# Three dense groups of a graph layer moved from the second stage behind the last step, with other cuts for the early scatters

## The diff under test

Stage B gets 16 dense groups in place of 19, and the post part 10 in place of 7; every group of C, the softmax and D has a number lower by three. The cuts of the early scatters become 105, 112, 112 and 120 partitions from steps 0, 16, 28 and 41 on (before: 108, 112, 112, 120 from 0, 12, 28, 37), and the first part of the late rows has 2432 rows, 19 tiles, in place of 2048, 16 tiles; the second part stays at 896 rows, 7 tiles. The late tiles lie in other buffers.

```diff
-LEVELS = ((0, 108, 123), (12, 112, 123), (28, 112, 124), (37, 120, 124))
-LATE_N = (2048, 896)
+LEVELS = ((0, 105, 123), (16, 112, 123), (28, 112, 124), (41, 120, 124))
+LATE_N = (2432, 896)
...
-    A_N, B_N, G_N, S_N = 17, 19, 2, 5
+    A_N, B_N, G_N, S_N = 17, 16, 2, 5
...
-    assert D_DENSE < NV and POST_N == 7
+    assert D_DENSE < NV and POST_N == 10
...
         def late_buf(k, c):
 
-            return ring[:, c, :] if k == 0 else e_t[:, c, :]
+            return node[:, c, :] if k == 1 else ring[:, c, :] if c < 4 else e_t[:, c - 4, :]
```

More of the change, by code:

```diff
@@ L84, in build @@
         at = [at[k] + (late_parts[-1][2][k + 1] - late_parts[-1][2][k]) * (v1 - v0) * ST for k in range(2)]
-    assert at == [LATE_N[0], sum(LATE_N)] and all(n == t * LP for n, t in zip(LATE_N, LT)) and LT[0] <= 4 * ST and LT[1] <= 2 * ST
+    assert at == [LATE_N[0], sum(LATE_N)] and all(n == t * LP for n, t in zip(LATE_N, LT)) and LT[0] <= 6 * ST and LT[1] <= 2 * ST
     EDGES_LAST = E - (P - 1) * T
```

## What the kernel has to compute

```python
def reference(x, src, dst, W_msg, b_msg, W_upd, b_upd, W, att_src, att_dst):
    # layer 0: messages of the edges are summed at dst, then an update of every row
    messages = concat([x[src], x[dst]], -1) @ W_msg + b_msg
    agg = segment_sum(messages, dst, num_segments=N)
    x = layernorm(x + concat([x, agg], -1) @ W_upd + b_upd)
    # layer 1: attention over the edges of a row and its self loop
    ei = concat([edge_index, self_loops]);  src, dst = ei
    h = (x @ W.T).reshape(n, H, HD)
    alpha = leaky_relu(sum(h * att_src, -1)[src] + sum(h * att_dst, -1)[dst], 0.2)
    e = exp(alpha - segment_max(alpha, dst)[dst]);  e = e / segment_sum(e, dst)[dst]
    out = segment_sum(h[src] * (e[:, :, None] + 1.0), dst)
    return layernorm(x + out.reshape(n, -1))
```

## Baseline

| What | Value |
|---|---|
| Median of three runs | 1214.46 us (1214.12 to 1216.52) |
| Profiled execution: its own time, its span | 1212.48 us, 1210.8 us |
| Busy: PE, DVE, ACT, POOL | 1066.3, 955.9, 813.4, 791.0 us |
| Stage B, first to last product with the degrees (DVE) | 288.40 to 554.41 us |
| GpSimd's scatters of the steps of D, 196 | 190.3 us busy, 971 ns mean |
| Issue to landing of a dense store, median | 2.9 us |

### One profiled run, no edit

How to read it: one execution, slowest core, us unless ns; L and a number is a source line. 1 busy time by engine, 2 the same in 40 slices (tenths; PEclk the granted TensorE clock), 3 DMA queues, 4 the chain that set the end, 5 groups by cost and what they waited for, 6 DMA issues and landing times.

```text
span 1210.8 us, 24806 instructions
## 1 busy us (share of the span) xinstructions
PE 1066.3 (88%) x6666; PEld 847.5 (70%) x6666; DVE 955.9 (79%) x3619; ACT 813.4 (67%) x3392; POOL 791.0 (65%) x834
## 2 busy tenths in 40 slices
PE   2899999998999999997899999999689999999960
PEld 1888888887888888886777777777455555555540
DVE  6577778777888888886888888886888988888850
ACT  0455555554776776765788888889657778777760
POOL 6677777775667666632777777772025777667775
PEclk9999999999999999999999999999889999999995
DMA  2366656654777777766677777776459999999750
GB/s 81 102 171 173 171 166 160 177 163 126 237 227 236 227 238 230 229 211 202 199 219 238 227 227 235 227 218 207 157 167 299 286 283 282 286 279 288 230 179 31
DMA packets 191165, 250.89 MB, mean 207 GB/s; under 512 B 29267, under 2 KB 99553, under 8 KB 191028
## 3 DMA queue, kind: packets, MB, share of 16 engines
q1 hardware_dynamic: 164308, 210.22, 54.9%
q0 software_dynamic: 26720, 39.10, 13.3%
HBM read 144.30 MB, written 117.91 MB: 217 GB/s over the span
## 4 chain that ended last, share of the span: by engine, by line
DVE 30%; PE 28%; ACT 20%; issue 13%; POOL 5%; DMA 2%; SPq 0%; DVEq 0%; POOLq 0%; ACTq 0%
ACT squares L1118 10%; PE bank L878 8%; ACT squares_e L1118 4%; PE bank L864 3%; DVE rows L1885 3%; DVE delta L1600 3%; DVE rows L1875 3%; DVE out_st L1460 2%; DVE x_t L1439 2%; ACT root_z L1133 2%; ACT rows L1272 2%; PE bank L903 2%; PE bank L919 2%; PE bank L909 2%; POOL out L813 2%
## 5 line engine op out<-in xcount | busy, mean ns | idle before, releaser
L878 PE MATMUL bank<-w_yz,x_t 128*128 128x256 f32 x1568 | 404.9, 388 | 15.5 <-DVE out_st L1460 6.1
L1118 ACT ACTIVATE squares<-bank 128x256 bf16<-128x256 f32 (+1 forms) x784 | 290.1, 377 | 69.8 <-PE bank L880 69.3
L878 PEld LDWEIGHTS bank<-w_yz,x_t 128*128 128x128 f32 x1568 | 271.4, 193 | 68.7 <-issue 13.8
L764 POOL DMA_INDIRECT rows<-h_rows,q_i x196 | 196.8, 1004 | 94.1 <-issue 89.5
L799 POOL DMA_INDIRECT out<-rows,dst_inner x196 | 190.3, 971 | 92.1 <-issue 56.9
L721 POOL DMA_INDIRECT ring<-in_x,heads_all x196 | 187.1, 955 | 87.2 <-issue 49.0
L721 POOL DMA_INDIRECT ring<-in_x,src_i x196 | 185.6, 947 | 69.1 <-issue 64.4
L1460 DVE TENSOR_TENSOR out_st<-bank,s_z 128x256 f32<-128x256 f32 x382 | 162.1, 424 | 13.4 <-DVE s_z L1455 0.2
L1118 ACT ACTIVATION_READ_ACCUMULATOR squares<-bank 128x1 f32 (+1 forms) x784 | 157.6, 201 | 0.0
L1455 DVE RECIPROCAL s_z<-root_z 128x2 f32<-128x2 f32 x382 | 62.2, 163 | 97.5 <-ACT root_z L1133 92.4
L864 PEld LDWEIGHTS bank<-ident,x_in 128*128 128x128 f32 (+1 forms) x784 | 91.2, 142 | 66.3 <-issue 58.8
(11 more groups left out here) (310 smaller groups left out, 2165.9 us busy)
## 6 DMA issues: line engine op xcount, KB each, us to landing
x_in<-in_x SPq DMA_DIRECT2D x195, 256.0 KB
out<-out_st SPq DMA_DIRECT2D x195, 256.0 KB, 2.9
src_rows<-delta SPq DMA_DIRECT2D x49, 264.0 KB
rows<-src_rows SPq DMA_DIRECT2D x49, 264.0 KB
h_rows<-delta SPq DMA_DIRECT2D x49, 264.0 KB
node_rows<-node SPq DMA_DIRECT2D x49, 256.0 KB
ring<-node_rows SPq DMA_DIRECT2D x49, 256.0 KB, 4.2
sum_rows<-rows SPq DMA_DIRECT2D x49, 256.0 KB, 3.5
```

Source lines behind the costliest of these rows:

```text
L764: pool.indirect_dma_start(rows[:, t, :], None, h_rows.rearrange("p (t c) -> (p t) c", c=HA), bass.IndirectOffsetOnAxis(ap=q_i[:, t:t + 1], ...
L878: pe.matmul(bank[0:parts, b, j * 256:j * 256 + 256], x_t[:, k % 2, r:r + parts], w_yz[:, :], start=j == 0, stop=True, skip_group_check=True)
L1118: return nc.scalar.activation(squares_to, in_, ACT.Square, scale=float(D) ** -0.5, accum_out=out1)
```

## A guess before measuring

It took stage B as bound by a PE, ACT and DVE chain and the end by POOL's scatters. The sum −4.5 + 3.8 = −0.7 us from 1214.46 gave 1213.7 us, between 1211.3 and 1216.0 us.

## Timing with the edit

New time over old: 0.9972, so close to no change.

The changed kernel takes 1211.82 us, median of 20 runs (1209.12 to 1213.35); the kernel before, run as often, 1214.68 us (1212.70 to 1216.52). The medians differ by 2.9 us, where 0.7 us had been forecast. The ratio, taken over all the runs, is 0.9972 with a 95% interval of 0.9966 to 0.9978, that is 3.4 us less (2.7 to 4.1). The profiled execution of the change took 1211.86 us with a span of 1210.1 us; that of before, at 1212.48 us, was a quick one of its kind, so the two spans differ by 0.7 us only. The stages therefore have to be compared one by one, and over more traces than two.

What follows compares the result with a forecast made beforehand.

Steps and rivals of the forecast that it cites:

- three more late tiles: On POOL's path at the end, scatter follows scatter; each late tile costs 1.28 us, three cost 3.8 us.
- the forecast's range: Whole kernel: 1213.7 us expected, between 1211.3 and 1216.0 us.
- the 0.2% within which it was expected to stay: Whole kernel: chance 0.60 for within 0.2%, 0.25 for faster and 0.15 for slower by more.
- the size of a group in stage B: Stage B, PE, ACT and DVE chain: a dense group lengthens its step, costing 1.5 us; three fewer give about 4.5 us.
- The simple reading: Stage B: group's step against the plain step beside it, 2.0 us a group, 6 us in all; set aside.
- The dense groups behind the last step: At the end: three more end about 9.5 us later, stored by 1190; waiting tiles come at 1194, some 4 us slack.
- the opposite case: At the end: ten post groups at 4.7 us each make the last seven tiles wait, costing 2 to 3 us, 1216.5 us.

## Review

### Why the prediction was wrong

The medians fell by 2.9 us, and the forecast was 0.7 us, the difference of two larger terms: 4.5 us gained in stage B, 3.8 us paid for three more late tiles. The direction was right; the time lies in the forecast's range, but the change is clear of the 0.2% within which it was expected to stay.

**The main cause of the gain: three dense groups fewer in stage B, 5.7 us.** From its first to its last product with the degrees, stage B takes 266.8 us with 19 groups (mean of three traces, 266.6 to 267.1), 264.7 us with 18, 262.5 us with 17 and 261.1 us with 16 (two traces, 261.0 and 261.2), all with the same granted clock of 0.83 from 288 to 298 us. Moving the groups alone, with the old cuts and late tiles, made the kernel 7.2 us faster (interval 5.3 to 8.6 us). In the one trace of that kernel stage B took 259.8 us, 1.3 us less than the others with 16 groups, because the clock did not fall at its start: the first step took 4.59 us in place of 5.89 us. That part is the luck of an execution and not the change.

**The step that failed is the size of a group in stage B**, put at 1.5 us, 4.5 us for three, and measured at 1.9 us, 5.7 us for three. The mechanism was right, the size was off. It came from 3 × 11.37 − 2 × 16.31: three spans of two steps against two spans of three steps, as the old pattern showed them. Two things were wrong in it. The long span of 16.31 us was one that followed a short one; behind a long span it takes 16.20 us, as most spans do in the changed kernel, where all have three steps. And the difference of large multiples makes much of 0.11 us: with 16.20 the same sum gives 1.7 us a group, 5.1 us for three, and the long spans that stay lose their 0.11 us as well. Worked through the pattern of all 19 groups, eight short spans become five long ones and a plain step of 4.84 us (8 × 11.37 − 5 × 16.20 − 4.84 = 5.1 us), and seven long spans get 0.11 us shorter (0.8 us): 5.9 us, near the 5.7 us measured. The simple reading, the step with a group (6.7 us) less the step without (4.7 us), gave 2.0 us a group and 6 us in all; the prediction had set it aside, and it was nearer.

**The three late tiles cost what was forecast.** Forecast 3.8 us, 1.28 us each. The late part takes 31.8 to 32.6 us with 23 tiles (five traces, mean 32.1) and 35.4 to 36.3 us with 26 (three traces, mean 35.9): 3.8 us more. With the cuts and late tiles changed alone the kernel was 3.5 us slower (interval 2.1 to 4.9 us).

**What stood in no term: the stretch behind the last scatter is 0.8 us shorter.** It is 11.5 us in all five traces with 23 late tiles and 10.7 us in all three with 26. The traces show where: the last scatter has landed 2.2 us behind its start in both, and then comes a DRAIN instruction of GpSimd at the end of the program, not counted as busy in the views, which takes 8.73 us in each of the five and 8.00 us in each of the three. The late tiles' buffers are not what decides it, as the kernels with groups moved alone have the new buffers and 8.73 us. What sets the length of the DRAIN stays open; the early cuts and the number of late tiles changed together in every run.

**The dense groups behind the last step stayed off the path, as forecast.** About 4 us of slack were forecast; the last dense store was issued 6.5 us before the first tile that waits for all of them, and with the 2.9 us that a dense store takes to land that leaves 3.6 us. The price set on the opposite case, 2 to 3 us if the ten groups there took 4.7 us each in place of 3.16 us, does not follow from its own terms: ten times 1.54 us, less the 4 us of slack, is some 11 us. From the fifth on they came 3.3 us apart, so the case did not arise. With three late tiles fewer ahead of that wait the margin is gone: with the groups moved alone, that tile began 2.8 us behind the issue of the last store, after 0.58 us of idle time in place of 0.30 us. So the three extra late tiles bought 0.3 us at this wait, 1.0 us had the tile ahead not been slow, at a price of 3.8 us, and the old cuts with the moved groups are the faster kernel, 1207.5 us.

The sum with the measured terms: −5.7 + 3.8 − 0.8 = −2.7 us, against 2.9 us measured between the medians and 3.4 us by the ratio. What is left over is smaller than the differences between executions, above all those of stage C, 249.7 to 252.5 us. C follows the granted clock in its first 30 us: 249.7 to 250.9 us at 0.94, 251.2 us at 0.89, 252.1 to 252.5 us at 0.83. The three traces with 16 groups all have 0.94, but so has one of the three with 19 groups; whether the move makes this clock higher more often is not settled. Of the 7.2 us that the groups alone gained, 5.7 us are the groups in B; whether the rest is the clock at the start of B and C in each of its runs is not shown.

### What to carry to other kernels

Work that is dealt unevenly over the steps of a stage is best sized by the length of the whole stage, or by the step with it against the step without it; a difference of multiples of two spans magnifies a tenth of a microsecond, here 5.1 us in place of 4.5 us. Stage lengths are compared between traces whose granted clock is alike: one trace here had 1.3 us from the clock that looked like a gain of the change. When two terms of opposite sign nearly cancel, each needs a bound of its own before a sum of 0.7 us is believed. And where one change has a gain in an early stage and a price in the tail, running each half alone shows both: here −7.2 and +3.5 us, which also says that nearly all of the price was not needed.

### What the runs showed of the hardware

One late tile in each execution took longer than the 0.98 us of the others, 1.52 to 2.55 us, and always at the moment when the DVE, done with the dense groups, multiplied two SBUF tensors over 784 elements a partition (1.52 us). The rows of POOL and of the DVE, first in the kernel before, then in the changed one:

```profile
1177.82 1.81 POOL L813 DMA_INDIRECT out<-ring,late_i  x1 [0.30 <-issue]
1177.30 1.52 DVE L1857 TENSOR_TENSOR heads_all<-heads_all,first_end 128x784 f32<-128x784 f32 x1
```

```profile
1183.76 2.41 POOL L813 DMA_INDIRECT out<-ring,late_i  x1 [0.31 <-issue]
1183.84 1.52 DVE L1857 TENSOR_TENSOR heads_all<-heads_all,first_end 128x784 f32<-128x784 f32 x1
```

The tile ends 0.81 us behind the end of the product in both, and 0.80 to 0.82 us behind it in all eight traces, whether it began 0.22 us ahead of the product or 0.81 us into it. In stage C the gathers of GpSimd that began inside one of the DVE's products of 784 elements there (0.96 to 0.98 us) ended 0.87 to 0.89 us behind its end, fifteen of fifteen. So GpSimd's DMA looks as if held until the product ends. The Trainium skill, GPSIMD Engine Reference, section 1 (Specifications), says that GpSimd shares its SBUF interfaces with VectorE and meets contention with DVE instructions that read two SBUF inputs; the trace agrees in time, 2.41 us in place of 0.98 us, but no run took the product away.

TensorE's clock can fall a second time at the start of stage C in one execution of a program and not in another, with the same work around it and nearly the same busy time (2.9 and 2.7 of 5 us); it costs 1.6 us in an execution that has it (7.25 against 5.63 us for the step), more than half of what the whole change gained.
